# Two cross-attention layers in float32 on one core: a rebuilt opening, inverses spread by DMA, normalization on VectorE, a new order of one group's probabilities

## The edit

Four things change, here cut to their core.

1. The opening. The raising of the semaphores is shared: three engines raise a third each of those that are needed early, GpSimd the others later. The first tokens come in four DMAs, one a tile, ahead of all else; masks and parameter rows are issued from ScalarE's queue; the query weights are loaded before the key weights, and GpSimd makes both of their parts. All four token transposes come before the keys' product, in banks of their own (keys too), and the first scores stand before the second query product. Masks are prepared later on VectorE.
2. The first attention's next tokens are normalized by VectorE in place of GpSimd.
3. In the first attention, ScalarE's and VectorE's split of the last group's transposed probabilities (`p_hi_`, `p_lo_`) stands ahead of the next batch's first scores.
4. In the second attention the inverses of heads 0 to 11 are taken by one VectorE instruction, stored to DRAM and loaded back repeated over 32 rows; three of four `spread_inverse` products go. The last four heads keep theirs. With it SyncE issues the last stacks' DMAs (`pair(1)`) after the last sums.

```diff
+        def begin(eng, part):
+            for sem_ in soon[part::3]:
+                if sem_ is not ident_ready:
+                    eng.sem_inc(sem_, ONE)
+            eng.sem_inc(begun, 1)
+            eng.wait_ge(begun, 3)
...
-            inputs0(0)
+            for t in range(TT):
+                sp.dma_start(tok0[:, t:t + 1, :], tokens(x)[:, 0:1, t:t + 1, :]).then_inc(tile_loaded[t], 16)
             sp.dma_start(ctok0, ctx.rearrange("(i b) c d -> (b c) i d", b=B // PAIRS)).then_inc(ctx_loaded, 16)
...
             weights0(2)
+            weights0(0)
             weights0(1)
...
+                    def inverses_out():
+                        wait_apart(sp, (r_ready, at(0, b, 2, 1)))
+                        sp.dma_start(inv_rows.rearrange("h (t n) -> (h t) n", t=TT), s_early).then_inc(inv_stored, 16)
...
                         sums(HG * c + 2)
+                        if c == G - 1:
+                            sums(H - 1)
                         if ahead:
                             pair(1)
-                    sums(H - 1)
...
-                def normed_tokens(nb):
-                    pool.wait_ge(tok_normed, at(0, nb, 3, 2))
-                    for t in range(TT):
-                        last = pool.tensor_scalar(tok0[:, t, :], tok0[:, t, :], mv[:, t, 0:1], rstd[:, t:t + 1],
-                                                  ALU.subtract, ALU.mult)
-                    last.then_inc(tok_normed, 1)
...
+            def weights_q():
+                pool.wait_ge(w0_loaded[2], 16 + ONE)
+                for k in range(KT):
+                    pool.tensor_scalar(W[:, 0, 0, k, :], first_w[2][:, k, :], 1.0, 0.0,
+                                       ALU.mult, ALU.add).then_inc(w0_q_hi, 1)
+                for k in range(KT):
+                    pool.wait_ge(w0_q_hi, k + 1 + ONE)
+                    pool.tensor_tensor(W[:, 0, 1, k, :], first_w[2][:, k, :],
+                                       W[:, 0, 0, k, :].bitcast(F32), ALU.subtract).then_inc(w0_qo, 1)
...
                     if ahead:
                         q_hi(b, "nQ0", kind, b + 1)
-
+                    p_hi_(b, 3)
+                    if ahead:
                         exp(b + 1, 0)
-                    p_hi_(b, 3)
...
+                    def inverses_in():
+                        wait_apart(act, (inv_stored, at(0, b, 16, 16)))
+                        for k in range(G - 1):
...
+                            act.dma_start(inv_body[:, k, :], inv_rows[k * HG:(k + 1) * HG, :].unsqueeze(1)
+                                          .to_broadcast([HG, HD, S])).then_inc(inv_spread[k], 16)
...
                     if ahead:
-                        norm0_inverse(b + 1)
+                        norm0_apply(b + 1)
                     p_lo_(b, 1)
...
+                    p_lo_(b, 3)
+                    if ahead:
                         less_max(b + 1, 0)
-                    p_lo_(b, 3)
...
-                    def inverse(q):
-                        if q == 0:
-                            for r in range(2):
-                                dve.wait_ge(o_moved[r], at(0, b, 128, 16 * EARLY // 2))
-                        part = s_early[:, q * P:(q + 1) * P]
-                        dve.reciprocal(part, part).then_inc(r_ready, 1)
+                    def inverse():
+                        for r in range(2):
+                            dve.wait_ge(o_moved[r], at(0, b, 128, 16 * EARLY // 2))
+                        dve.reciprocal(s_early, s_early).then_inc(r_ready, 1)
...
                     if not last:
-                        spread_inverse(0)
                         project(b, "nV2", 0, 1)
-                        spread_inverse(1)
                         project(b, "nV3", 0, 1)
-                        spread_inverse(2)
+                        spread_last()
                         project(b, "nV4", 0, 1)
-                        spread_inverse(3)
                         output(0, range(KT - 1))
```

More of the change, by code:

```diff
@@ L129, in results @@
         out += [u for _, _, u in sorted(fillers(c, last) + turn)]
-    out += [f"B{k}" for k in range(KT)] if last else ["nV0", "nV1", "B0", "nV2", "B1", "nV3", "B2", "nV4", "B3"]
+    out += [] if last else [f"nV{t}" for t in range(TT + 1)]
     return out + [f"O{t}" for t in range(TT)]
@@ L229, in at, with program @@
     return b * per + (base + max(n, 0) + ONE)
[L232 removed]
+def program(nc, x, ctx, mask_bool, mask_int, w, x1, xm, x2, q_parts, k_parts, inv_rows, out):
     es = ExitStack()
@@ L376, in program @@
         r_ready = sem("r_ready")
+        inv_stored = sem("inv_stored")
+        inv_spread = [sem(f"inv_spread{k}") for k in range(G - 1)]
+        o_scaled = sem("o_scaled")
+        b_full = sem("b_full")
         as_hi = sem("as_hi")
@@ L414, in program @@
             at_row += (4 * D if name in ("fc_b", "mlp_b1") else D) // P
+        NROW = at_row
+        for name in ("k_b1", "v_b1"):
+            col[name] = at_row
+            at_row += D // P
         NPAR = at_row
@@ L418, in par @@
             return cols[:, col[name] + k:col[name] + k + 1]
-        par_rows = ex_[0:NPAR, 832:832 + P]
+        par_rows = ex_[0:NROW, 832:832 + P]
+        kv_rows = raw[0:G, 0, 0:2 * P].rearrange("p (n two) -> p two n", two=2)
         maskf = ex_[:, 0:B * C]
@@ L442, in program @@
         c_hi = sem("c_hi")
+        tile_loaded = [sem(f"tile_loaded{t}") for t in range(TT)]
+        first_turned = sem("first_turned")
+        first_split = sem("first_split")
+        k_full = sem("k_full")
+        w0_q_hi = sem("w0_q_hi")
         v_full = sem("v_full")
@@ L473, in applied, with spread_bank @@
             return (4 * B if L.index else 0) + steps(L) * (q // 2 + 1) - 1 + q % 2
+        def spread_bank(last):
+            return bank[use1("O1", last) % 2 if last else 2]
         passed = sem("passed")
@@ L643, in batch @@
                         sums(HG * c)
+                        if c == G - 1:
+                            inverses_out()
+                            if last:
+                                inverses_in()
                         if (SHIFT + TURN) // 2 in turned:
@@ L868, in spread @@
                 def spread(nb, b):
-                    pool.wait_ge(kl_ready, 1 + ONE)
                     if b is not None:
                         pool.wait_ge(s0_full, since(b, 2 * G, 2 * G))
-                    for h in range(2):
-                        for c in range(G):
+                    for c in range(G):
+                        if c % 2 == 0:
+                            pool.wait_ge(kl_ready, c // 2 + 1 + ONE)
+                        for h in range(2):
                             last = pool.tensor_tensor(
@@ L1112, in batch @@
                     o_hi_(b, 2)
-                    if ahead:
-                        q_hi(b, "nQ1", kind, b + 1)
-                    else:
+                    if not ahead:
                         o_hi_(b, 3)
@@ L1240, in as_hi_, with inverses_in @@
                             wait_apart(act, (pv_step, at(0, b, BSTEP, BSTEP)))
-                        wait_apart(act, (pb_free, at(0, b, USES, use1(f"B{k}", last) + 1)))
+                        wait_apart(act, (o_scaled, at(0, b, G, k + 1)))
                         act.activation(AS[0][:, :, k, :], oa[:, k, :].rearrange("p (t n) -> p t n", t=TT),
                                        ACT.Identity, bias=par("v_b1", k)).then_inc(as_hi, 1)
+                    def inverses_in():
+                        wait_apart(act, (inv_stored, at(0, b, 16, 16)))
+                        for k in range(G - 1):
+                            n = BSTEP - TT - 1 + k
+                            if lo_by_pool(n):
+                                wait_apart(act, (p_lo_pool, at(0, b, LO_POOL, lo_count(n))))
+                            else:
+                                wait_apart(act, (p_lo, at(0, b, BSTEP - LO_POOL, lo_count(n))))
+                            act.dma_start(inv_body[:, k, :], inv_rows[k * HG:(k + 1) * HG, :].unsqueeze(1)
+                                          .to_broadcast([HG, HD, S])).then_inc(inv_spread[k], 16)
                     if not last:
+                        inverses_in()
                         hi(b, "nV0")
@@ L1303, in mlp @@
                         batch(b, g, False)
+            act.dma_start(maskr, mask_bool.rearrange("b c -> (b c)").partition_broadcast(P)).then_inc(mask_loaded, 16)
+            act.dma_start(mask2, mask_int.rearrange("(o b) c -> o (b c)", o=1)).then_inc(mask_loaded, 16)
+            for name in order:
+                rows = (4 * D if name in ("fc_b", "mlp_b1") else D) // P
+                act.dma_start(par_rows[col[name]:col[name] + rows, :],
+                              w[name].rearrange("(c n) -> c n", n=P)).then_inc(par_loaded, 16)
+            act.dma_start(kv_rows.rearrange("p two n -> p n two"),
+                          w["kv_b"].rearrange("(c n two) -> c n two", n=P, two=2)).then_inc(par_loaded, 16)
+            act.wait_ge(begun, 3)
```

(60 more changed lines are left out.)

229 lines of the change are left out of this document (114 added, 115 removed).

## The program it belongs to

```python
def layer0(x, ctx):                      # x (4,512,512), ctx (4,64,512), 16 heads of 32
    y = layer_norm(x) * ln1_w + ln1_b
    q, k, v = heads(y @ q_w + q_b), heads(ctx @ k_w + k_b), heads(ctx @ v_w + v_b)
    s = where(mask, q @ k.T / sqrt(32), min)
    h = merge(softmax(s) @ v) @ cproj_w + cproj_b + x
    y = gelu(layer_norm(h) @ fc_w + fc_b)            # 512 -> 2048
    return h + y @ proj_w + proj_b

def layer1(ctx, x):                      # the queries are x, the keys and values [ctx; x]: 576
    q = heads(x @ q_w + q_b)
    k, v = interleaved_heads(concat([ctx, x]) @ kv_w + kv_b)
    s = where(mask, q @ k.T / 32, -inf)
    h = merge(softmax(s) @ v) @ out_w + out_b + x
    y = gelu((rmsnorm(h) * post_w) @ mlp_w1 + mlp_b1)
    return y @ mlp_w2 + mlp_b2 + x

out = layer1(ctx, layer0(x, ctx))
```

## The kernel as it stood

| what | value |
|---|---|
| time, median of 3 runs (lowest to highest) | 1686.44 us (1681.1 to 1687.58) |
| the profiled execution: time, span | 1682.77 us, 1680.9 us |
| busy share of the span: PE, DVE, ACT, POOL | 92%, 58%, 41%, 34% |
| chain that ended last: PE, DVE, issue, ACT, POOL | 72%, 12%, 6%, 4%, 3% |

### One profiled run, no edit

The page is one execution under the profiler, slowest core; times in us unless marked ns, Lnnn a source line. Parts: engine busy times, 40 slices in busy tenths (PEclk is TensorE's granted clock), DMA queues, the critical chain, the costliest instruction groups (busy, mean ns, idle before and its releaser), DMA issues.

```text
span 1680.9 us, 22743 instructions
## 1 busy us (share of the span) xinstructions
PE 1539.1 (92%) x6881; PEld 1162.9 (69%) x6881; DVE 980.3 (58%) x1607; ACT 688.4 (41%) x1273; POOL 574.2 (34%) x555
## 2 busy tenths in 40 slices
PE   3687898999999999899999999999978899999998
PEld 3566776677878777666666667667635677877886
DVE  4666675654333333578867858886995764233332
ACT  3444434431111111288668838865865441111110
POOL 2545636205050322345434614452664404031000
PEclk9889999999999999999999999999978999999999
DMA  4112124301010132623223323331412501010011
GB/s 155 43 36 82 49 97 157 113 1 51 0 50 0 44 122 97 185 90 124 81 91 98 114 70 108 116 98 72 125 57 69 194 1 50 0 36 15 0 50 50
DMA packets 60042, 125.67 MB, mean 75 GB/s; under 512 B 9877, under 2 KB 10266, under 8 KB 59954
## 3 DMA queue, kind: packets, MB, share of 16 engines
q1 hardware_dynamic: 52914, 101.61, 18.1%
q0 software_dynamic: 7040, 23.07, 4.1%
HBM read 89.73 MB, written 34.60 MB: 74 GB/s over the span
## 4 chain that ended last, share of the span: by engine, by line
PE 72%; DVE 12%; issue 6%; ACT 4%; POOL 3%; DMA 2%; SPq 1%; ACTq 0%; DVEq 0%; POOLq 0%
PE bank L2253 20%; PE bank L2241 19%; PE bank L2089 6%; DVE RA L1395 4%; PE bank L2125 3%; PE bank L2139 3%; PE bank L2148 3%; PE bank L2140 3%; PE bank L2102 3%; PE bank L2085 3%; PE bank L1912 2%; DMA RA<-rows_ 1%; DVE FA L1631 1%; PE bank L1963 1%; POOL FA L900 1%
## 5 line engine op out<-in xcount | busy, mean ns | idle before, releaser
L2253 PE MATMUL bank<-W,RA 128*128 128x512 f32 x1536 | 378.2, 398 | 8.4 <-DVE RA L1395 8.4
L2241 PE MATMUL bank<-RA,W 128*128 (+1 forms) x1536 | 376.3, 397 | 3.6 <-POOL W L788 2.1
L2253 PEld LDWEIGHTS bank<-W,RA 128*128 128x128 f32 x1536 | 286.1, 188 | 80.8 <-DVE RA L1395 13.7
L2241 PEld LDWEIGHTS bank<-RA,W 128*128 128x128 f32 x1536 | 288.1, 188 | 76.1 <-issue 6.8
L942 POOL TENSOR_TENSOR RA<-FA,RA 128x512 fp32r<-128x512 f32 (+1 forms) x160 | 223.9, 1404 | 315.9 <-ACT FA L1211 315.3
L1284 ACT ACTIVATE FA<-bank,cols 128x512 f32<-128x512 f32 x128 | 88.2, 689 | 545.0 <-PE bank L2241 544.9
L1789 DVE CAST RA<-FA 128x512 fp32r<-128x512 f32 x128 | 59.8, 467 | 357.0 <-ACT FA L1284 357.0
L1395 DVE TENSOR_TENSOR RA<-FA,RA 128x512 fp32r<-128x512 f32 x288 | 248.6, 864 | 6.9 <-ACT FA L1211 2.2
L1210 ACT ACTIVATE RA<-bank 128x512 fp32r<-128x512 f32 (+1 forms) x320 | 190.5, 595 | 102.2 <-PE bank L2125 98.1
L1631 DVE TENSOR_REDUCE FA<-bank 128x1 f32<-128x512 f32 x256 | 172.8, 687 | 57.3 <-PE bank L2102 49.2
L1211 ACT ACTIVATE FA<-bank 128x512 f32<-128x512 f32 (+1 forms) x320 | 189.5, 592 | 0.0
(11 more groups left out here) (160 smaller groups left out, 1748.6 us busy)
## 6 DMA issues: line engine op xcount, KB each, us to landing
RA<-k_parts SPq DMA_DIRECT2D x96, 144.0 KB
FA<-after_layer SPq DMA_DIRECT2D x12, 1024.0 KB, 6.0
RA<-q_parts SPq DMA_DIRECT2D x96, 128.0 KB
k_parts<-FA SPq DMA_DIRECT2D x16, 576.0 KB, 2.8
after_att<-FA SPq DMA_DIRECT2D x32, 256.0 KB, 2.1
q_parts<-FA SPq DMA_DIRECT2D x16, 512.0 KB, 2.6
raw<-in_L_xattn_mlp_w_dram POOLq DMA_DIRECT2D x32, 256.0 KB, 3.1
RA<-after_att SPq DMA_DIRECT2D x10, 512.0 KB, 6.2
```

Of the source, the lines that this page charges most:

```text
L2241: op = pe.matmul(bank[FC1_BANK[i]][:, :], W[:, slot, a, k, i * P:(i + 1) * P], yT_[:, ds(b * (2 * KT * S) + (d * KT + k) * S, S)], start=( ...
L2253: op = pe.matmul(bank[4 + t][:, :], gs[:, a, i, t * P:(t + 1) * P], W[:, slot + 1, d, i, :], start=(i == 0 and a == 0 and d == 0), stop=(i ...
```

## On the chip

Run time went down by 2.3%.

The changed kernel takes 1646.35 us (median of 4 runs, 1644.75 to 1651.89) against 1686.9 us of the kernel before beside it: ratio 0.9771, 95% interval 0.9754 to 0.9788. That is 40 us less, where 27 were forecast; it lies inside the range of 1644 to 1676. The profiled execution took 1644.96 us.

A forecast was written before the change was run, and what follows sets the result against it. TensorE was taken to bound the second attention, chains across engines the opening and first attention. Off 1686.4 us came 10, 7 plus 3, and 9, 29 in all, with 2 back: 1659 us, range 1644 to 1676.

The forecast's parts named there:

- PE waits 13.3 us for GpSimd there: First attention: with VectorE normalizing the next tokens in place of GpSimd, TensorE's (PE's) wait shrinks; 7 us off.
- The probabilities put first: First attention: splitting the last group's probabilities earlier shortens PE's low-part wait, and GpSimd's relief its 4.3 us wait; 3 us off.
- Shared raising: Opening: several engines raising semaphores in place of GpSimd alone saves some 4 us, within the 10 us taken off.
- Taking that conversion off the path between keys and queries: Opening: GpSimd splits the query weights early, out of the path between keys and queries; within the 10 us taken off.
- 9 us off net: Second attention: dropped products took 10.0 us of PE and 1.3 us of waiting over four batches; 1.5 us back for last heads.
- New waits: Whole kernel: 2 us given back on the forecast time for waits that the change newly brings.

## Review

### Why the prediction was right in its range and wrong in its parts

The time lies in the range, but the three parts of the sum do not hold: 10 us were taken off the opening, 10 off the first attention and 9 off the second, and the stages gave 13.7, 26.3 and -2.2. That the sum came within 13 us of the time is in part luck: 20 us more than forecast in the first two stages stand against 11 us less in the third.

*The main cause* of the 40 us is the first attention, 217.9 us before and 191.6 after, and in it the normalization of the next batch's tokens, which GpSimd did in 8.27 us and VectorE does in 1.92. With the normalization alone put back on GpSimd, the stage took 211.0 us, 19.4 more, and the kernel 1665.13 us. Four programs that leave the stage as it is took 191.8 to 195.3 us, so this is clear of scatter. By batch, from one first value product to the next (the last column goes to the first MLP product), in us:

| program | batch 1 | batch 2 | batch 3 | batch 4 |
|---|---|---|---|---|
| before | 57.2 | 55.8 | 55.0 | 50.0 |
| changed kernel | 45.9 | 48.2 | 48.2 | 49.2 |
| normalization back on GpSimd | 55.5 | 52.8 | 52.1 | 50.6 |
| last group's old order back | 51.3 | 50.4 | 50.8 | 49.0 |

*The step that was too small* here: "PE waits 13.3 us for GpSimd there; ... so I take 7 us off." The size was read from the time in which TensorE stood, and halved because VectorE's added time falls ahead of low parts that TensorE waits for. As an account of standing this holds: with the normalization back on GpSimd TensorE stood 8.3 us longer, and the wait that VectorE's normalization brings did appear, 4.5 us in two batches, for a bank that VectorE frees with a query product's low part. Because of it the second and third batch gained 4.6 and 3.9 us, not the whole 6.35 us by which the link of the chain got shorter. What the sum put at nothing is TensorE's clock: the same 903 products took 11.1 us longer, at 0.92 of full speed in place of 0.99, and it was low behind the waits (0.68 over the 5 us behind a wait of 4.7 us). Also left out was the first batch, which gained 9.5 us (6.0 of them the clock): there GpSimd's weight parts and divisions no longer stand behind its normalization.

*"The probabilities put first shorten PE's 6.3 us wait ... 3 us off"*: the sign was right, the size and the place were not. With the old order put back the stage took 201.4 us, 9.8 more. The wait did shrink, from 6.3 to 0.9 us, but the gain on the chain lies in the low part of the second query product, which moves ahead of sums and an output's low part on VectorE: in the third batch 8.6 us of chain became 5.2. Of the 9.8 us, 4.3 are again the clock. In the second and third batch the two effects together (6.8 and 6.5 us) nearly make up the gain (7.6 and 6.8). In the first batch they overlap: 14.9 us for a gain of 11.2.

*The opening*: "Shared raising should give some 4 us" fell short for this program. With one engine raising everything, the first value product came 11.2 us later: the normalization of the first tokens started 6.4 us late, and it took 5.9 us longer because it then ran into GpSimd's conversion of the query weights, a collision that the kernel before did not have. Taking that conversion off the path between keys and queries was right: with its high parts back on ScalarE the first query product started at 33.38 us for 26.97, and the first value product came 9.3 us later. The two do not add up to the 13.7 us gained; how they overlap was not taken apart.

*The second attention*: "9 us off net" is what failed outright. (The 10.0 us behind it belong to three batches and not to four, as the prediction has it: the stretch read holds 18 of 24 such instructions.) The turn between batches did shrink, by 10.5 us over the three turns (105.8 to 95.3). But at the loop's two restarts the first ten steps took 38.4 us in place of 29.2, 9.2 more. VectorE stood 4.54 us without an instruction where it had stood 2.49, TensorE waited for it, and then ran at half clock. With eight semaphore increments ahead of the loop, the gap was gone, the ten steps took 25.8 us for both restarts, and the kernel took 1638.66 us (ratio 0.9717 against 0.9771; the intervals just touch, the spans differ by 6.6 us). With the old spreading put back, in code whose restart is short as well, the rest of the program behind the first MLP product took 5.7 us more than that. So the term was worth about 6 us, an estimate from two profiled executions, and the restart, which moves with the place of the code, took it back. "New waits" were granted 2 us, for loads that come late; the loads of the repeated inverses were not on the chain of the turn read, but in three turns TensorE waited 5.6 us for the last heads' inverses, where its first spreading product had waited 1.3.

What stays open: from the first MLP product to the end the programs took between 1398.3 us (eight increments) and 1415.2 us (old order of the last group), mostly with the same instructions. The restarts explain part of it. The three turns, too, took between 94.1 and 102.0 us in the six programs with the new spreading, and why is not known. Part may be scatter between executions: the changed kernel's own four times lie 7.1 us apart.

### What to carry to other kernels

When work moves from a slow engine to a fast one, neither the idle time of the engine that waits nor the difference of the two links is the price: look at what now stands behind the work on the fast engine, at what no longer stands behind it on the slow one, and at TensorE's clock, and compare batch by batch before a sum that fits is believed. A product taken out of a loop pays only if the loop's restart does not take it back: look at each engine's first instruction behind the jump, and at whether it waits for code. And where a program's code has moved, compare stages by marks of their own before the total is credited to an edit.

### What the runs showed of the hardware that was not expected

- A loop's restart costs VectorE between nothing and 5.1 us (from 967.26 us, the jump, to 972.40), depending on where the code lies: with eight instructions more ahead of the loop, and nothing else changed, the wait vanished. While it waited, two packets of code were loaded; in the kernel before, which restarted in 3.1 us, one was loaded in that time and a second behind the first instruction. The Trainium skill says, in "Runtime: NRT & Kernel Launch", section "Instruction fetch mechanics", that "Branching breaks sequential prefetch": a jump to a place outside the two blocks that an engine holds has to load it first. The packets, and their absence in the faster kernel, agree with that.
- VectorE and GpSimd can hold each other up. A normalization of 0.54 us (median) took 6.4 us while GpSimd ran eight instructions back to back, and four low parts of the key weights took 4.14 us beside GpSimd's subtractions and 2.42 us without them. The Trainium skill, in "SBUF — State Buffer", section "Who interferes with whom", describes a port pair that the two share and lock against each other for an instruction. These runs agree that one blocks the other, but here the wait lasted for the rest of a series of eight GpSimd instructions, the longest of which took 1.25 us.
- TensorE fell to the lower clock level right after waits of 3.43 us and of 7.5 us and ran at 0.50 through the first products behind them (2.79 us of work took 5.46). Here a wait thus cost more than its length.
